# A 3-layer cross- and self-attention kernel with experts: first loads laid out by use, maxima written where TensorE turns them, a new order

## The chip, the cores and the metric

The kernel runs on 8 cores of one Trainium2 chip, each with the same program on its own part of the rows; no core speaks to another. The time is device microseconds of the slowest core, from the runs of one compiled program. Each core has TensorE (PE), VectorE (DVE), ScalarE (ACT), GpSimd (POOL) and SyncE (SP), which here only starts DMAs. Lower is better.

## What is computed

Two decoders follow one another on x, 4 batches of 512 rows of 128 features. Layer 0 is cross attention to a context of 154 rows with a mask of keys, and a layer norm. Layer 1 is causal self attention, layer 2 cross attention to the same context without a mask, each with residual and layer norm; then come 8 experts of width 512 of which each row takes two, and a last layer norm. All attentions have 16 heads of 8 features:

```
scores = einsum('bhqd,bhkd->bhqk', q, k) / sqrt(8)
attn   = softmax(scores); out = einsum('bhqk,bhkd->bqhd', attn, v) @ Wo + bo
x      = layernorm(x + out)
```

## The kernel before

**Tiling.** A core has one batch and every second row of it. Layer 0 is done for all 512 rows of the batch (the second layer needs them as keys), the other layers for its own 256. The work is cut in six units (LAYER, ROWS): 0 and 1 are layer 0 with 256 rows each, 2 and 3 are layer 1, 4 and 5 layer 2, with 128 rows each. The 16 heads go in four groups of four; a head of a group has a strip of 32 partitions. In a strip lie 8 rows of the high part of q, 8 and 8 more for the parts that make the product of two fp32r factors exact, one row for the mask (MASK_ROW) and one or two for the row's maximum (MAX_ROW).

**Steps.** A projection ("proj", L871 on TensorE) is split by ScalarE (L427) and VectorE (L660) in a high and a low part, and picked into strips by products with 0/1 matrices `select` ("q stack", "k stack", L899). The select matrices are made at the start from a pattern and a mask of strips, by VectorE (make_select, L649) and ScalarE (L433). "a" are the scores with queries on partitions (L949), only there so that VectorE can take each row's negative maximum (L690). "cut" (L692 to L706, VectorE) splits a group's maxima into a part rounded to fp32r, written with a cast at row MAX_ROW of the strips, and the rest, written at MAX_ROW + 1 with a subtraction. "max" turns that tile on TensorE (L967) by a product with the fp32r identity, and VectorE adds it to q_stack (L713). "b" are the scores with keys on partitions, from which the maximum is now already subtracted (L983, L990), ScalarE takes the exponential (L482), "av" multiplies by V (L1010). Then "o", "turn", "turn back", "y" (output matrix), "norm" (its square root on GpSimd), and for the experts "h", "out", "acc". "spin" are products of zeros on TensorE in a bank that nobody reads; the first number is how many, the second only makes the word unique.

**Order.** ORDER_TEXT is one list of steps. Every engine goes through it and does its own share of each step, in that order, waiting on counting semaphores. So an engine's queue is strictly in the order of the text, and a step that waits holds all behind it on that engine. The steps in EMPTIED use two PSUM banks in turn ("job banks", take_job_bank): a step waits until the job two places before it has been emptied. Scores a use two banks of their own, and b two.

**The start.** SP starts the loads: ctx_t, the query and key weights of layer 0, the first half of x_t, consts (identity, four patterns, small columns; 327 KB), the second half of x_t; it waits for consts, and goes on with the other weights, x0, rows, w, masks, and those of the experts. ACT starts two small ones, cols and the mask of keys. GpSimd clears k_ctx, k_tail and k_self (L530 to L532), VectorE clears max_parts, v_ctx, v_self (L619, L633 to L635) and sets the columns of ones (set_ones, L626, L630). TensorE spins 8 times ahead of the list (WARM_UP).

Of the kernel before, what the change touches and what calls it, by code (L numbers as in the profile page):

```python
# [40 lines left out]
MASK_ROW, MAX_ROW = 3 * HD, 3 * HD + 1  # L41

# [15 lines left out]
def tiles(u):  # L58
    return ROWS[u] // P
# [48 lines left out]
WARM_UP = 8  # L108
# [15 lines left out]
CUT_SLOTS = 2  # L124
# [17 lines left out]
av.2.0 av.2.1 cut.2.3 a.3.0.3 a.3.0.1 max.2.3 av.2.2 a.3.1.2 a.3.0.2 b.2.3.0 a.3.0.0 a.3.1.3 b.2.3.1 cut.3.0 a.3.1.1
v.self1 max.3.0 a.3.1.0 av.2.3 o.2 b.3.0.0 cut.3.1 max.3.1 k_stack.self1.1 b.3.1.0 b.3.0.1 turn.2 spin.1.24 a.3.3.2
a.3.3.0 turn_back.2 b.3.1.1 a.3.2.0 y.2 b.3.0.2 a.3.3.3 a.3.2.1 b.3.1.2 b.3.0.3 a.3.3.1 b.3.1.3 av.3.0 norm.2 cut.3.3
a.3.2.2 max.3.3 a.3.2.3 proj.q.4 av.3.1 cut.3.2 b.3.3.0 max.3.2 q_stack.4.0 b.3.2.0 b.3.3.1 a.4.0.1 a.4.0.0 b.3.2.1
a.4.1.0 b.3.3.2 cut.4.0 a.4.1.1 b.3.2.2 max.4.0 a.4.2.0 a.4.3.1 b.3.3.3 b.3.2.3 cut.4.1 a.4.3.0 a.4.2.1 max.4.1
b.4.0.0 av.3.2 cut.4.3 cut.4.2 max.4.2 b.4.0.1 av.3.3 o.3 max.4.3 b.4.1.0 b.4.2.0 av.4.0 b.4.1.1 turn.3 b.4.3.0
b.4.2.1 av.4.1 turn_back.3 b.4.3.1 av.4.2 y.3 av.4.3 o.4 spin.1.20 turn.4 spin.3.3 turn_back.4 norm.3 y.4 proj.q.5
spin.7.10 norm.4 q_stack.5.0 h.0.1 a.5.2.0 a.5.1.0 h.0.2 a.5.2.1 a.5.3.0 a.5.0.1 h.0.0 cut.5.2 a.5.0.0 h.0.3 cut.5.0
a.5.1.1 a.5.3.1 max.5.0 out.0.2 max.5.2 logits.0 b.5.0.0 b.5.2.0 cut.5.3 out.0.3 cut.5.1 max.5.3 out.0.1 b.5.0.1  # L150
top_two.0 max.5.1 b.5.3.0 b.5.2.1 av.5.0 b.5.3.1 b.5.1.0 share.0 out.0.0 share_turn.0 b.5.1.1 b2.0 h.0.4 acc.0.0
# [30 lines left out]
CLEARED = {"ctx0": 2, "self0": 3, "self1": 3, "ctx2": 2}  # L182

def build(nc, ins, out):
    ctx = ExitStack()
    with ctx:
# [13 lines left out]
        consts = sb("consts", [P, 5 * P + 2 + E + GH])  # L200
        masks = sb("masks", [P, 4 * P])
        ident = consts[:, 0:P]
        one_q, one_k = consts[:, 5 * P:5 * P + 1], consts[:, 5 * P + 1:5 * P + 2]
        expert_no = consts[:, 5 * P + 2:5 * P + 2 + E]
        own_strip = consts[:, 5 * P + 2 + E:5 * P + 2 + E + GH]
# [5 lines left out]
        w = sb("w", [P, 4 * NL, P])  # L211
        cols = sb("cols", [P, 5 * NL + E * FC])
# [17 lines left out]
        x_t = [sb("x0_t", [P, S]), sb("x1_t", [P, S]), sb("x2_t", [P, OWN]), sb("x3_t", [P, OWN])]  # L230
        ctx_t = sb("ctx_t", [P, CTX_COLS])
# [955 lines left out]
```

## Time and profile before

| what | us |
|---|---|
| three runs: median (lowest to highest) | 158.44 (158.1 to 159.0) |
| the profiled execution, its own time | 158.08 |
| its span on the slowest core (6), first to last instruction | 156.2 |
| spans of the eight cores | 153.3 to 156.2 |
| TensorE busy, share of the span | 141.4, 91% |
| VectorE | 100.2, 64% |
| ScalarE | 86.4, 55% |
| GpSimd | 29.9, 19% |

The busy time of TensorE is modelled at its ends and some of it overlaps. A product of fp32 operands stands as two records of TensorE. Lines are those of the kernel before.

### The profile page before, as it was taken

What the parts mean: (1) busy time and instruction counts of PE and PEld (TensorE: products, weight loads), DVE (VectorE), ACT (ScalarE), POOL (GpSimd) and SP (SyncE); (2) the same over time, 40 slices, a digit from 0 to 9 for tenths busy, and PEclk for the clock granted to TensorE, in tenths of its full rate; (3) what the DMA queues carried; (4) which work ended last, traced back from release to release, by engine and by line L of the source; (5) the groups of instructions that cost most, each with busy time, mean ns of one, the idle gap of its engine ahead of it and who ended that gap; (6) DMA issues with size and microseconds to landing.
All of it is one profiled execution on the core that took longest, in us unless ns stands there. A gap on an engine that the chain in (4) does not pass through costs nothing.

```text
span 156.2 us, 3488 instructions; the slowest of 8 cores (153.3 to 156.2 us)
## 1 busy us (share of the span) xinstructions
PE 141.4 (91%) x1259; PEld 110.6 (71%) x1263; DVE 100.2 (64%) x329; ACT 86.4 (55%) x213; POOL 29.9 (19%) x46
## 2 busy tenths in 40 slices
PE   6869979999999999889989999988999998989990
PEld 2346659666656568666778798854889798989880
DVE  6893998894637988568789647235376543266253
ACT  3165725765678524671585376542896665368250
POOL 8960450000120021200001200013204100242001
PEclk9977995999999999999999999999999999999999
DMA  3559999800000000000000000000000000000000
GB/s 88 138 96 262 361 328 273 228 25 0 4 0 0 4 0 0 0 6 0 0 0 4 0 4 0 0 4 0 4 2 2 0 4 0 0 17 4 0 0 17
DMA packets 4657, 7.33 MB, mean 47 GB/s; under 512 B 665, under 2 KB 2082, under 8 KB 4642
## 3 DMA queue, kind: packets, MB, share of 16 engines
q1 hardware_dynamic: 4496, 7.10, 15.7%
q8 instruction: 10, 0.16, 0.4%
q10 hardware_dynamic: 146, 0.02, 0.1%
q14 instruction: 5, 0.04, 0.1%
HBM read 6.99 MB, written 0.13 MB: 46 GB/s over the span
## 4 chain that ended last, share of the span: by engine, by line
PE 61%; DVE 14%; issue 10%; ACT 6%; DMA 4%; POOL 3%; SPq 1%; POOLq 0%; DVEq 0%
PE bank L1010 10%; PE bank L949 9%; PE bank L990 9%; PE bank L899 5%; PE bank L1069 5%; PE bank L1087 4%; DMA consts<-in_consts 4%; PE bank L967 2%; PE bank L956 2%; DVE neg_max L690 2%; PE bank L1039 2%; PE bank L1106 2%; PE bank L993 2%; PE bank L885 2%; PE bank L983 1%
## 5 line engine op out<-in xcount | busy, mean ns | idle before, releaser
L482 ACT ACTIVATE probs<-bank 128x512 f32<-128x512 f32 (+2 forms) x64 | 32.3, 530 | 25.7 <-PE bank L993 13.6
L690 DVE TENSOR_REDUCE neg_max<-bank 128x2 f32<-128x308 f32 (+3 forms) x64 | 36.2, 594 | 9.4 <-PE bank L949 5.9
L574 POOL TENSOR_TENSOR rstd<-var_eps,minus_half 128x1 f32<-128x1 f32 (+1 forms) x6 | 3.6, 607 | 75.0 <-DVE var_eps L754 75.0
L1069 PE MATMUL bank<-x_t,w 128*128 128x128 f32 x128 | 17.0, 279 | 0.2 <-ACT v_self L518 0.2
L1069 PEld LDWEIGHTS bank<-x_t,w 128*128 128x128 f32 x128 | 15.3, 191 | 0.9 <-issue 0.6
L949 PE MATMUL bank<-k_ctx,q_stack 128*128 128x462 f32 (+2 forms) x48 | 15.2, 373 | 0.7 <-DVE neg_max L690 0.5
L990 PE MATMUL bank<-q_stack,k_self 128*128 128x128 f32 x96 | 15.3, 284 | 0.0
L990 PEld LDWEIGHTS bank<-q_stack,k_self 128*128 128x128 f32 x96 | 13.3, 193 | 0.9 <-issue 0.4
L990 PE MATMUL bank<-q_stack,k_ctx 128*128 128x256 f32 (+1 forms) x64 | 12.6, 310 | 0.4 <-ACT probs L482 0.2
L1010 PE MATMUL bank<-probs,v_ctx 128*32 128x256 f32 (+1 forms) x256 | 12.9, 330 | 0.0
L518 ACT ACTIVATE v_self<-bank,cols 128x128 f32<-128x128 f32 x32 | 9.1, 376 | 5.8 <-PE bank L1069 5.8
L713 DVE TENSOR_TENSOR q_stack<-bank,q_stack 128x128 fp32r<-128x128 f32 (+1 forms) x24 | 7.9, 330 | 6.8 <-PE bank L967 6.8
L1106 PE MATMUL bank<-warm 128*128 128x512 bf16 x29 | 11.0, 509 | 1.3 <-DVE warm L610 1.2
L949 PE MATMUL bank<-k_self,q_stack 128*128 128x512 f32 x24 | 11.1, 480 | 0.7 <-DVE k_self L676 0.4
L518 ACT ACTIVATE hidden_own<-bank,cols 128x128 f32<-128x128 f32 x32 | 9.0, 376 | 4.0 <-PE bank L1069 4.0
L990 PEld LDWEIGHTS bank<-q_stack,k_ctx 128*128 128x128 f32 x64 | 9.3, 199 | 2.6 <-DVE q_stack L713 1.5
L949 PEld LDWEIGHTS bank<-k_ctx,q_stack 128*128 128x128 f32 x48 | 8.7, 201 | 2.6 <-issue 1.5
L967 PE MATMUL bank<-ident_r,max_parts 128*128 128x128 f32 x32 | 8.0, 291 | 1.2 <-DVE max_parts L706 1.1
L993 PE MATMUL bank<-causal,ident 128*128 128x256 bf16 x32 | 9.1, 284 | 0.0
L1010 PEld LDWEIGHTS bank<-probs,v_ctx 128*32 128x32 f32 x256 | 6.7, 109 | 3.0 <-issue 0.2
L1087 PE MATMUL bank<-w,hidden_own 128*128 128x128 f32 x64 | 8.6, 279 | 0.0
L1087 PE MATMUL bank<-w,v_self 128*128 128x128 f32 x64 | 8.5, 278 | 0.0
(136 smaller groups left out, 251.7 us busy)
## 6 DMA issues: line engine op xcount, KB each, us to landing
w<-in_e_w SPq DMA_DIRECT2D x1, 2048.0 KB, 12.4
rows<-in_rows SPq DMA_DIRECT2D x1, 704.0 KB, 7.9
w<-in_w SPq DMA_DIRECT2D x1, 512.0 KB, 8.8
consts<-in_consts SPq DMA_DIRECT2D x1, 327.0 KB, 5.5
w<-in_w SPq DMA_DIRECT2D x2, 128.0 KB, 3.4
x_t<-in_x_t SPq DMA_DIRECT2D x2, 128.0 KB, 5.3
x<-in_x SPq DMA_DIRECT2D x1, 256.0 KB, 5.8
masks<-in_masks SPq DMA_DIRECT2D x1, 256.0 KB, 9.1
```

What stands on the lines that cost most here:

```text
L482: act.activation(probs[slot % PROB_SLOTS][:, at:at + wide], bank[B_BANKS[nth_b[step[1:]] % 2]][:, 0:wide], ACT.Exp, scale=SCALE).then_inc( ...
L518: last = act.activation(hidden[e][:, c, :], job(step)[:, c * P:(c + 1) * P], ACT.Gelu, bias=cols[:, 5 * NL + n:5 * NL + n + 1])
L690: dve.tensor_reduce(to, src, AX.X, ALU.max, negate=True).then_inc(done["a_taken"], 1)
L713: dve.tensor_tensor(q, job(step)[:, 0:ROWS[u]], q.bitcast(F32), ALU.add).then_inc(done["max_added"], 1)
L949: last = pe.matmul(dst[:, at:at + heads * nk], q_stack[u][:, g, t * P:(t + 1) * P], key_rows(u)[:, g, j:j + heads, 0:nk], start=at == 0, s ...
L967: last = pe.matmul(dst[:, t * P:(t + 1) * P], max_parts[NTH["cut", u, g] % CUT_SLOTS][:, t, :], ident_r[:, :], start=True, stop=True)
L990: last = pe.matmul(to, key_rows(u)[:, g, j, c * P:(c + 1) * P], q_stack[u][:, g, :], start=i == 0 and c == 0, stop=not masked, skip_group_ ...
L993: last = pe.matmul(dst[:, (i + 1) * wide - 2 * P:(i + 1) * wide], ident16[:, :], causal[:, 2 * P:], start=False, stop=True, skip_group_che ...
L1010: last = pe.matmul(bank[AV_BANK][strip(j), m * nq:(m + 1) * nq], v_of(u, c)[:, GH * g + j, :], slot[:, at:at + nq], start=g == 0 and c == ...
L1069: last = pe.matmul(dst[:, c * P:(c + 1) * P], w1[:, e, c * P:(c + 1) * P], x_t[NL][:, P * t:P * (t + 1)], start=True, stop=True)
L1087: last = pe.matmul(out_at(t, e), hidden[e][:, c, :], w2[:, FC * e + c, :], start=c == 0, stop=c == FC - 1)
L1106: pe.matmul(bank[SPIN_BANK][:, :], warm[:, 0:P], warm[:, :], start=True, stop=True, skip_group_check=True)
```

## The change

The loads of the first steps are laid out in the order of their use, each with its weights beside it: `first` (context and key weight), `patterns` (the 0/1 patterns as bytes), `second` (half the queries and their weight), `x_rest`, `third` (the context's tail rows by strip, value and output weight), `ident`. The small columns go with `cols` on ACT's queue. SP then waits for x_rest, not consts, and w and masks come ahead of x0 and rows. Of the four select matrices VectorE makes three and ScalarE one (for queries). The maxima are written by the reduction itself, as fp32r, into the tile that TensorE turns; the second part and the step "cut" are gone, and there are seven such tiles, cleared by GpSimd, which also takes over clearing v_ctx and v_self; k_self is cleared behind the tails of ctx0. `scaled` shares its memory with `y`. The order is another one: the same steps without the 24 cuts, 17 spins in the list where there were 25, and 6 ahead of it where there were 8.

```diff
-WARM_UP = 8
+WARM_UP = 6
-CUT_SLOTS = 2
+MAX_SLOTS = 7
...
-proj.k.ctx0 spin.3.13 proj.q.0 k_stack.ctx0.1 spin.3.16 q_stack.0.1 spin.1.23 k_stack.ctx0.0 a.0.3.1 q_stack.0.0
-a.0.2.1 proj.q.1 a.0.0.0 v.ctx0 a.0.0.1 q_stack.1.0 a.0.0.2 spin.1.17 a.0.3.0 a.0.1.2 q_stack.1.1 cut.0.0 a.0.2.2
-a.0.3.2 max.0.0 a.1.3.2 a.1.2.2 b.0.0.0 cut.0.3 a.0.1.1 a.0.2.0 max.0.3 b.0.0.1 a.0.1.0 proj.k.ctx2 a.1.0.2 b.0.3.0
...
-o.0 b.1.0.0 max.1.2 turn.0 b.1.2.0 b.1.0.1 max.1.3 a.1.1.0 turn_back.0 b.1.3.0 b.1.0.2 cut.1.1 y.0 b.1.3.1 max.1.1
-b.1.2.1 av.1.0 b.1.1.0 spin.2.19 norm.0 b.1.3.2 b.1.2.2 spin.2.22 proj.q.2 proj.k.self0 b.1.1.1 spin.1.25 q_stack.2.0
...
+proj.k.ctx0 spin.3.11 proj.q.0 proj.q.1 spin.1.17 q_stack.0.0 k_stack.ctx0.0 k_stack.ctx0.1 spin.2.16 a.0.1.0 v.ctx0
+a.0.0.0 q_stack.0.1 a.0.1.2 a.0.0.2 a.0.0.1 proj.k.ctx2 a.0.1.1 q_stack.1.1 a.0.2.0 v.ctx2 max.0.0 a.0.3.0 a.0.2.2
+b.0.0.0 a.0.3.1 a.0.2.1 max.0.1 q_stack.1.0 b.0.0.1 a.0.3.2 a.1.3.0 b.0.1.0 max.0.2 a.1.0.0 b.0.0.2 max.0.3 a.1.1.0
...
+max.1.1 a.1.3.1 max.1.0 av.0.3 o.0 b.1.0.0 b.1.1.0 a.1.2.0 turn.0 a.1.3.2 b.1.0.1 a.1.2.2 b.1.1.1 turn_back.0 b.1.0.2
+max.1.3 a.1.2.1 b.1.1.2 y.0 b.1.3.0 av.1.0 max.1.2 b.1.3.1 av.1.1 norm.0 b.1.3.2 b.1.2.0 proj.q.2 proj.k.self0 b.1.2.1
...
-CLEARED = {"ctx0": 2, "self0": 3, "self1": 3, "ctx2": 2}
+CLEARED = {"ctx0": 2, "self0": 5, "self1": 5, "ctx2": 2}
...
+                sp.dma_start(first[:, :], ins["first"]).then_inc(first_in, 16)
+                sp.dma_start(patterns[:, :], ins["patterns"]).then_inc(patterns_in, 16)
+                sp.dma_start(second[:, :], ins["second"]).then_inc(second_in, 16)
+                sp.dma_start(x_rest[:, :], ins["x_rest"]).then_inc(x_late, 16)
+                sp.dma_start(third[:, :], ins["third"]).then_inc(third_in, 16)
+                sp.dma_start(ident[:, :], ins["ident"]).then_inc(ident_in, 16)
+                sp.wait_ge(x_late, 16)
+                sp.dma_start(w[:, :, :], ins["w"]).then_inc(late_w, 16)
+                sp.dma_start(masks[:, :], ins["masks"]).then_inc(mask_in, 16)
                 sp.dma_start(x0[:, :, :], ins["x"].rearrange("(t p) d -> p t d", p=P)).then_inc(xres_in, 16)
...
                 pool.memset(k_ctx[:, :, :, :].bitcast(F32), 0.0).then_inc(cleared, 1)
                 pool.memset(k_tail[:, :, :, :].bitcast(F32), 0.0).then_inc(cleared, 1)
-                pool.memset(k_self[:, :, :, :].bitcast(F32), 0.0).then_inc(cleared, 1)
+                pool.memset(v_ctx["ctx0"][:, :, :, :], 0.0).then_inc(v_cleared, 1)
+                for c in range(MAX_SLOTS):
+                    pool.memset(neg_max[c][:, :, :].bitcast(F32), 0.0).then_inc(max_cleared, 1)
                 pool.memset(minus_half[:, :], -0.5).then_inc(cleared, 1)
                 pool.memset(euler[:, :, :], float(np.e)).then_inc(cleared, 1)
+                pool.memset(v_self[:, :, :, :], 0.0).then_inc(v_cleared, 1)
+                pool.memset(v_ctx["ctx2"][:, :, :, :], 0.0).then_inc(v_cleared, 1)
...
+                pool.wait_ge(cleared, 4)
                 keep_tails(LAST_PART["ctx0"])
+                pool.memset(k_self[:, :, :, :].bitcast(F32), 0.0).then_inc(cleared, 1)
...
                     if step == ("proj", "k", "ctx0"):
-                        make_select("q", 0)
                         make_select("q", 1)
                     if step == ("proj", "q", 0):
-                        dve.tensor_copy(ident_r[:, :], ident).then_inc(exact_ready, 1)
+                        dve.wait_ge(v_cleared, 1)
+                        set_ones("ctx0")
+                        dve.wait_ge(ident_in, 16)
+                        dve.tensor_copy(ident_r[:, :], ident[:, :]).then_inc(exact_ready, 1)
...
-                    to = neg_max[u][:, t:t + len(item), GH * g + j:GH * g + j + heads]
+                    slot = by_max.index((u, g))
+                    at = MAX_ROW + STRIP * j
+                    to = neg_max[slot % MAX_SLOTS][:, t:t + len(item), at:at + STRIP * (heads - 1) + 1:STRIP]
...
                     wait(dve, "a_ready", step)
+                    if NTH[step] == 1:
+                        dve.wait_ge(max_cleared, MAX_SLOTS)
+                    if n == 0 and slot >= MAX_SLOTS:
+                        wait(dve, "max_ready", ("max", *by_max[slot - MAX_SLOTS]))
                     dve.tensor_reduce(to, src, AX.X, ALU.max, negate=True).then_inc(done["a_taken"], 1)
-
-                def cut_max(step):
...
-                    dve.tensor_copy(hi, m).then_inc(done["cut_step"], 1)
-                    wait(dve, "cut_step", step)
-                    dve.tensor_tensor(p[:, 0:nt, MAX_ROW + 1:P:STRIP], m, hi.bitcast(F32), ALU.subtract).then_inc(done["cut_done"], 1)
```

## Rows read from the trace of the kernel before

**Rows 1.** The cores: span and mean granted TensorE clock.

```profile
core 3: 153.3 us, clock 0.994
core 6: 156.2 us, clock 0.978
```

**Rows 2.** Stretches of core 6: length, busy us (instructions) by engine, clock, DMA.

```profile
14.00:30.00 16.00, 14.29 (x84) 11.21 (x85) 14.54 (x45) 9.69 (x32) 4.08 (x9) 0.89 1.00 309
...
36.00:46.00 10.00, 9.05 (x70) 6.12 (x63) 5.11 (x20) 6.77 (x15) 1.62 (x3) 1.00 0.01 2
...
76.00:104.00 28.00, 27.58 (x364) 23.17 (x366) 17.64 (x54) 16.64 (x33) 1.48 (x3) 1.00 0.01 2
104.00:111.00 7.00, 5.78 (x38) 3.76 (x36) 2.93 (x13) 2.45 (x6) 2.92 (x6) 1.00 0.00 0
```

Engines stand as PE, PE's weight loads, DVE, ACT, POOL; clock is the granted share.

**Rows 3.** The chain of waits of core 6: start, length, what.

```profile
2.11 5.54 DMA consts<-in_consts
...
9.05 0.42 PE bank L899 x2
...
10.24 1.39 PE bank L1106 x3
...
19.80 1.15 DVE max_parts L704
20.98 0.39 DVE max_parts L706
21.41 0.44 PE bank L967 x2
```

**Rows 4.** The timeline of core 6, first 20 us: start, length, instruction.

```profile
6.62 0.40 DVE L630 MEMSET v_ctx<- 32x2 f32 x8
6.86 0.70 PE L885 MATMUL bank<-x_t,w 128*128 128x256 f32 x2 [0.26 <-DMA x_t<-in_x_t]
...
7.67 0.69 DVE L649 TENSOR_TENSOR select_k<-consts 128x512 fp32r<-128x512 f32 x1 [0.31 <-DMA consts<-in_consts]
...
8.85 0.45 ACT L427 ACTIVATE q_parts<-bank,cols 128x256 fp32r<-128x256 f32 x1
...
9.77 0.48 DVE L660 SCALAR_TENSOR_TENSOR q_parts<-bank,cols,q_parts 128x256 fp32r<-128x256 f32 x1
...
14.01 0.48 PE L949 MATMUL bank<-k_ctx,q_stack 128*128 128x462 f32 x1
...
14.12 1.12 DVE L676 TENSOR_SCALAR k_ctx<-bank,consts 32x320 fp32r<-32x320 f32 x2 [2.57 <-PE bank L902]
...
15.27 1.19 DVE L690 TENSOR_REDUCE neg_max<-bank 128x3 f32<-128x462 f32 x2
...
19.65 1.27 POOL L564 TENSOR_TENSOR x<-x,rows 128x512 f32<-128x512 f32 x1
```

**Rows 5.** The cast of the identity: core 0's two rows, then core 6's.

```profile
3.37 6.93 POOL L532 MEMSET k_self<- 128x8192 f32 x1
...
9.78 0.68 DVE L667 CAST ident_r<-consts 128x128 fp32r<-128x128 f32 x1
...
10.17 0.22 DVE L667 CAST ident_r<-consts 128x128 fp32r<-128x128 f32 x1
```

**Rows 6.** Groups by shape, core 6: the cut: busy us, mean ns, idle before.

```profile
L706 DVE TENSOR_TENSOR max_parts<-neg_max,max_parts 128x4 fp32r<-128x4 f32 x16 | 3.3, 205 | 0.5
...
L704 DVE CAST max_parts<-neg_max 128x4 fp32r<-128x4 f32 x16 | 2.6, 165 | 0.1
```

**Rows 7.** DMA issues of core 6: KB each, median us from issue to landing.

```profile
w<-in_w SPq DMA_DIRECT2D x1, 512.0 KB, 8.8
consts<-in_consts SPq DMA_DIRECT2D x1, 327.0 KB, 5.5
...
ctx_t<-in_ctx_t SPq DMA_DIRECT2D x1, 128.0 KB, 2.5
```

**Rows 8.** Core 6, the spins (L1106) alone, by stretch.

```profile
36.00:46.00 10.00, 1.14 (x4) 0.33 (x5) 1.00 0.01 2
```

More of the change, by code:

```diff
@@ L142 @@
[L142 to L151, printed above, removed]
@@ new lines @@
+a.5.2.1 a.5.0.0 h.0.1 a.5.0.1 h.0.0 out.0.2 max.5.0 out.0.1 logits.0 b.5.0.0 max.5.1 out.0.0 b.5.1.0 out.0.3 top_two.0
+b.5.0.1 max.5.3 max.5.2 b.5.1.1 av.5.0 b.5.3.0 b.5.2.0 share.0 av.5.1 b.5.3.1 share_turn.0 b.5.2.1 b2.0 h.0.4 acc.0.0
+av.5.2 acc.0.1 acc.0.2 h.0.5 acc.0.3 av.5.3 out.0.4 o.5 h.0.6 turn.5 out.0.5 turn_back.5 h.0.7 y.5 out.0.6 out.0.7
+norm.5 acc.0.4 acc.0.5 h.1.4 acc.0.6 acc.0.7 h.1.1 end.0 last.0 logits.1 out.1.4 h.1.0 out.1.1 h.1.3 top_two.1 out.1.0
+h.1.2 share.1 h.1.6 out.1.3 share_turn.1 out.1.2 b2.1 h.1.5 acc.1.0 h.1.7 acc.1.1 acc.1.2 out.1.6 acc.1.3 acc.1.4
@@ L156 @@
+out.1.5 out.1.7 acc.1.5 acc.1.6 acc.1.7 end.1 last.1
 """
@@ L197, in per_unit @@
                     two[u % 2][:, 0:per_row * ROWS[u]].rearrange(view, d=P) for u in range(UNITS)]
-        consts = sb("consts", [P, 5 * P + 2 + E + GH])
+        first = sb("first", [P, KCTX + P])
+        second = sb("second", [P, 2 * P + P])
+        third = sb("third", [P, GH * STRIP + 2 * P])
+        x_rest = sb("x_rest", [P, 2 * P])
+        patterns = sb("patterns", [P, 4 * P], U8)
+        ident = sb("ident", [P, P])
         masks = sb("masks", [P, 4 * P])
[L202 to L205, printed above, removed]
         ident_r = sb("ident_r", [P, P], F32R)
@@ L258, in build @@
         z = per_unit("z", 1, "p (t d) -> p t d")
[L259 removed]
+        scaled = [y[u][:, 0, :] for u in range(UNITS)]
         stats = [sb(f"stats{u}", [P, tiles(u), 6]) for u in range(UNITS)]
@@ L333, in parts_of, with weight, rows_of_queries, source_of_values @@
             return q_parts[key] if what == "q" else k_parts[key]
-        def source_of_keys(key):
-            return {"ctx0": ctx_t, "ctx2": ctx_t, "self0": x_t[1][:, 0:2 * P], "self1": x_t[1][:, 2 * P:S]}[key]
+        def weight(l, n):
+            if l == 0:
+                return (second[:, 2 * P:3 * P], first[:, KCTX:KCTX + P], third[:, GH * STRIP:GH * STRIP + P],
+                        third[:, GH * STRIP + P:GH * STRIP + 2 * P])[n]
+            return w[:, 4 * (l - 1) + n, :]
+        def rows_of_queries(u):
+            if LAYER[u] == 0:
+                return (second, x_rest)[u][:, 0:2 * P]
+            return x_t[LAYER[u]][:, ROW0[u]:ROW0[u] + ROWS[u]]
+        def source_of_keys(key):
+            return {"ctx0": first, "ctx2": first, "self0": x_t[1][:, 0:2 * P], "self1": x_t[1][:, 2 * P:S]}[key]
+        def source_of_values(key, t):
+            if key[0] == "c":
+                return (first, third)[t][:, 0:P]
+            return source_of_keys(key)[:, t * P:(t + 1) * P]
         def strip(j):
@@ L355, in pattern @@
         def pattern(what, half):
-            at = P * (1 + 2 * (what == "k") + half)
-            return consts[:, at:at + P]
+            at = P * (2 * (what == "k") + half)
+            return patterns[:, at:at + P]
         def b_at(u, n):
@@ L380, in build @@
         by_probs = [s[1:3] for s in ORDER if kind(s) == "b" and s[3] == 0]
-        by_cut = [s[1:] for s in ORDER if kind(s) == "cut"]
+        by_max = [s[1:3] for s in ORDER if kind(s) == "a" and s[3] == 0]
         nth_a = {s[1:]: i for i, s in enumerate(s for s in ORDER if kind(s) == "a")}
@@ L617, in _, with make_select @@
                 dve.memset(low_row[:, :], LOW).then_inc(key_masks, 1)
-                for c in range(CUT_SLOTS):
-                    dve.memset(max_parts[c][:, :, :].bitcast(F32), 0.0).then_inc(max_cleared, 1)
+                def make_select(what, half):
+                    shape = [P, G, P]
+                    every = pattern(what, half).rearrange("p (o n) -> p o n", o=1).to_broadcast(shape)
+                    strips = own_strip.rearrange("p (g o) -> p g o", o=1).to_broadcast(shape)
+                    dve.tensor_tensor(select[what, half][:, :, :], every, strips, ALU.mult).then_inc(picked[what], 1)
                 def set_ones(key):
@@ L961, in turn_max @@
                     _, u, g = step
-                    wait(pe, "cut_done", ("cut", u, g))
+                    wait(pe, "a_taken", LAST_A[u, g])
                     if NTH[step] == 1:
```

167 lines of the change are left out of this document (74 added, 93 removed).

## The prediction, on record before the changed kernel was seen

> **What bounds the kernel now.** I began with the cores, because the slowest sets the time. Core 3 ends after 153.3 us and core 6 after 156.2, with the same instructions and mean granted clocks of 0.994 and 0.978 [rows 1]. So 2.9 us of the time is clock and hand-over, and I read core 6. Next, the busy time by stretch. From 14 to 30 us VectorE is busy 14.54 of 16 us and TensorE 14.29, at a mean granted clock of 0.89; from 76 to 104 TensorE is busy 27.58 of 28 and VectorE 17.64 [rows 2]. So there are two regimes: up to about 30 us VectorE (the maxima) and TensorE both run almost full, and behind that TensorE alone decides, apart from the edges between layers (36 to 46, 104 to 111), where it idles 0.95 and 1.22 us and spins as well. Last, the chain of waits. It starts with the load of consts, 5.54 us from 2.11; the first pick of keys is at 9.05; and at 19.80 the cut of the first maxima is on it with 1.15 and 0.39 us before TensorE can turn them [rows 3].
>
> A measurement of this kernel tells a change from none at about 0.5%, 0.8 us.
>
> **Part 1, the first loads.** Before, what starts the picks is consts: 327 KB, the fourth transfer of the queue, with 711 KB up to its end, landed at 7.65 (2.11 + 5.54) [rows 3, 7]. After, picks need the patterns (64 KB, second) and the columns. Up to the patterns' end the queue has moved 208 KB. Bounds: ctx_t, 128 KB, landed 2.5 us after 0.74 [rows 7], so not before 3.2; x_t was in for the projection at 6.86 after 384 KB [rows 4], so not after that. I take 4.6, nearer the first by bytes. VectorE then makes the two halves for keys, 0.69 us each [rows 4], to 6.0; their input is bytes instead of f32, which no row shows. I bound it by no difference and by twice that duration, and take no difference, because the instruction writes the same 512 elements; at twice, +1.4 us falls into a wait for the queries. The mask row and the low part of the keys follow, two short ones, to about 6.7.
>
> The queries now set the pace. `second` ends at 400 KB, as x_t did at 384, so 6.9. Projection to 7.5, high part on ScalarE 0.45 to 8.0, low part on VectorE 0.48 to 8.5 [rows 4]. Behind it on VectorE lie the ones for ctx0, now moved here (0.40 and a few more [rows 4]), to 9.0, and the cast of the identity. The identity ends at 784 KB; with consts' 711 KB at 7.65 I put it at 7.8, not late. The cast took 0.22 us on core 6, but 0.68 on core 0, from 9.78, until the clearing of k_self ended on GpSimd at 10.30 [rows 5]. GpSimd now clears nine tiles more beside it: at k_self's 0.85 ns an element [rows 5], v_ctx is done at 4.3, the seven maxima tiles at 6.2, v_self at 8.2, the second v_ctx at 9.1. I take the cast as done at 9.3; 9.0 to 9.9 are its ends. The low part of the second queries, whose projection now comes first on TensorE, ends at 9.8, and it frees the bank that the first pick of keys needs. A pick of two groups takes 1.19 us (9.05 to 10.24) [rows 3], the strips on VectorE 1.12 [rows 4]: first strips to 12.1, second to 13.3. So VectorE begins the maxima at 13.3 instead of 15.27, 2.0 us earlier, and TensorE its first score at 12.6 (two spins behind the picks) instead of 14.01, 1.4 us earlier [rows 4].
>
> What cast and clearing do to each other is told as a rule by the Trainium skill, "SBUF — State Buffer", section "SBUF: two separate sides": VectorE in a two-port mode and GpSimd share a port pair under an exclusive lock, and the loser "fully blocks". By that rule, work of this kind beside the 6.93 us clearing of k_self could stall for all of it; core 0 agrees as far as it goes, its cast ended with the clearing.
>
> The clearing of k_self moves behind the tails of ctx0, to about 14.6 to 21.5. In that time VectorE reads PSUM in nearly everything, and the cast is past, since the strips that start the clearing lie behind it. Causal, x0 and beta_bo come on GpSimd behind k_self, near 24.6; the first residual is past 35, so I cost this at nothing. If the residual came before 24.6, it would wait the difference.
>
> On SP, the 512 KB of w moves ahead of masks, x0 and rows, and is issued when x_rest has landed, about 7.2. Before, it took 8.8 us behind more than a MB [rows 7]; with 256 KB and itself to move I put it at 12 (11 to 16). The keys of ctx2 reach TensorE seventeenth in the order, about 15, so nothing waits.
>
> **Part 2, no cuts.** Removed: 24 casts and 24 subtractions. A pair costs 0.165 + 0.205 = 0.37 us [rows 6]; the first cost 1.57 (19.80 to 21.37 in the chain), because its cast stood beside the addition to x0 on GpSimd, 1.27 us from 19.65 [rows 3, 4]. Four pairs lie before 30 us: 1.57 + 3 x 0.37 = 2.7 us off VectorE's full stretch. The other 20, 7.4 us, are where TensorE decides; I take nothing for them. The maxima write with a step of 128 bytes, and as fp32r; a row for this is the cut itself, which wrote so at 165 ns for 4 elements, so I bound it between nothing and 0.05 us each and take nothing. Seven slots for 24 groups: nothing waits, as the turn seven groups back is long done.
>
> **Part 3, the order.** Same products; spins fall from 33 to 23. In 36 to 46 four spins fill 1.14 us, and 0.95 is idle [rows 2, 8]: 2.1 us without work, at the edge to the first self layer. The new order has no spin there but six b, two av and two maxima turns between turn back and the next projection. I take 1.2 of the 2.1 (ends 0 and 2.1). At 104 to 111 the chain is the same one of turn, back, y, norm, and has nine spins for eleven: nothing.
>
> **The sum.** VectorE could reach the state of 30 us earlier by 2.0 + 2.7 = 4.7. TensorE can by 1.4 plus its idle time there, 16 - 14.29 = 1.7, so 3.1. The smaller counts, 3.1, and the edge adds 1.2: 4.3 us. The profiled execution took 158.08 (span 156.2 and 1.9 around it): 153.8. The median of the runs is 0.36 higher: **154.1 us**.
>
> **Rivals.**
> 1. The lead is partly lost once TensorE alone decides: its busy 14.29 of 16 in 14 to 30 says that little is left there. Then TensorE's 1.4 of start remain and 0.7 of its 1.7 idle: 2.1, 156.3 us. For it: what the new order does with its waits at 36 to 46 no row can tell. Against: the first cut alone kept the chain for 1.5 us [rows 3]. Chance 0.17.
> 2. More is gained. Core 6 had a low clock (1.2 instead of 2.4 GHz) for 16 x 0.11 x 2 = 3.5 us of 14 to 30 [rows 2]. If every core stays warm as core 3 did, 2.9 / 2 = 1.5 us per stretch goes too [rows 1], and the edge gives 2.1: 4.3 + 1.5 + 0.9 = 6.7, 151.7 us. Against: fewer spins early. Chance 0.13.
> 3. No change: the new order adds waits behind 30 us. The idle of one edge more for each of three edges, 3 x 1.2, undoes the gain but 0.7: 157.7 us. Chance 0.07.
> 4. Slower: the clock. With ten spins fewer, TensorE has idle time before 12 us and at edges; if the granted clock then falls for further stretches, each costs 1.5 us by cores 3 and 6. It decides from three more stretches on; with four, 4 x 1.5 - 4.3 = +1.7, 160.2 us. Against it: the granted clock is 1.00 in every stretch shown from 36 us on [rows 2]. Chance 0.05.
> 5. The change does not do what it says: byte patterns at twice the time on VectorE and ScalarE, the cast blocked to 9.9, the loads no earlier; the start then gains nothing and the cuts, bound by TensorE, 0.5: 158.0 us. Chance 0.03.
> My forecast, 153 to 155.5, has the other 0.55.
>
> The range takes in rivals 1 and 2: 151.6 to 157.2. Left out are 3, 4 and 5, 0.15, and the tails of the others. Faster by over 0.5%: 0.55 + 0.17 + 0.13 = 0.85. Within: rival 3 and 5 mostly, 0.09. Slower: 0.06.
>
> **What would show it.** In the new profile: patterns landed near 4.6 and the second queries' low part at 9.8; the cast of the identity up to 0.9 us long, ended with a clearing on GpSimd; first score near 12.6, first maximum near 13.3; no row of a cut; VectorE busy less by about 10 us; TensorE between 36 and 46 without spins and with under 0.9 us idle; w in by 12 with no wait of TensorE on it. If the first maximum comes at 13.3 and the end is not earlier, part 3 is wrong; if it comes at 15, part 1 is.

## The result and the profile after

The changed kernel takes 152.22 us (median of 4 runs, 151.84 to 152.85), the kernel before 158.37 (4 runs, 158.1 to 159.0): a ratio of 0.9609 with a 95% interval of 0.9582 to 0.9635, so 6.15 us less where 4.3 were forecast. The profiled execution took 151.89 us; its slowest core is now core 5, with a span of 150.1.

The cores of the changed kernel, span and mean granted clock:

```profile
core 1: 148.3 us, clock 1.000
...
core 5: 150.1 us, clock 0.989
...
core 6: 148.4 us, clock 1.000
```

Six of eight cores end within 0.2 us of 148.4; core 0 takes 149.5 and core 5 1.8 us more than core 1. Before, the spread was 2.9 us [rows 1]. Some runs of a kernel were disturbed and took longer; the ratios leave these out, the medians and the highest times do not. The stretches of core 5, in the columns of [rows 2]:

```profile
14.00:30.00 16.00, 15.81 (x123) 11.35 (x122) 12.48 (x37) 11.19 (x36) 11.04 (x10) 1.00 0.96 286
...
36.00:46.00 10.00, 9.00 (x87) 5.96 (x86) 5.88 (x20) 6.90 (x14) 1.62 (x3) 1.00 0.00 0
76.00:104.00 28.00, 26.33 (x339) 21.11 (x339) 13.49 (x43) 15.31 (x33) 4.39 (x9) 1.00 0.01 1
104.00:111.00 7.00, 6.50 (x55) 6.06 (x54) 3.30 (x8) 5.70 (x18) 0.00 (x0) 1.00 0.00 1
```

From 14 to 30 us TensorE is now busy 15.81 of 16 us (14.29 before) and VectorE 12.48 (14.54), and the granted clock is 1.00 instead of 0.89. VectorE's full regime is gone: TensorE alone decides from the first maxima on. Over the whole span VectorE fell from 100.2 to 88.1 us.

The start is read in the timeline of core 5 (start, length, instruction, in brackets the idle time before it and what ended it):

```profile
3.83 1.29 DVE L649 TENSOR_TENSOR select_k<-patterns,cols 128x512 fp32r<-128x512 uint8 x2 [2.15 <-DMA patterns<-in_patterns]
...
7.40 0.98 PE L896 MATMUL bank<-second 128*128 128x256 f32 x2 [2.32 <-DMA second<-in_second]
...
8.93 0.48 DVE L678 SCALAR_TENSOR_TENSOR q_parts<-bank,cols,q_parts 128x256 fp32r<-128x256 f32 x1 [2.70 <-ACT q_parts L447]
...
9.84 0.23 DVE L687 CAST ident_r<-ident 128x128 fp32r<-128x128 f32 x1
9.98 0.48 DVE L678 SCALAR_TENSOR_TENSOR q_parts<-bank,cols,q_parts 128x256 fp32r<-128x256 f32 x1
...
13.26 0.56 PE L960 MATMUL bank<-k_ctx,q_stack 128*128 128x462 f32 x1
...
14.29 2.88 DVE L717 TENSOR_REDUCE neg_max<-bank 128x3 fp32r<-128x462 f32 x5
...
15.82 6.94 POOL L581 MEMSET k_self<- 128x8192 f32 x1
```

The patterns landed at 3.83, and the two halves for keys took 1.29 us together, 0.65 each, against 0.69 from f32 [rows 4]. TensorE then waited 2.32 us for `second`, which landed at 7.40; the low part of the second queries ended at 10.46, the first score began at 13.26 and the first maximum at 14.29. The clearing of k_self stands beside the maxima, which read PSUM, and holds nobody up. The chain that ended last begins with the same two steps, start and length:

```profile
1.64 5.72 DMA second<-in_second
7.40 1.84 PE bank L896 x4
...
14.29 1.20 DVE neg_max L717 x2
```

On core 1 `second` was in earlier, and the cast of the identity ran beside a clearing on GpSimd:

```profile
7.83 0.95 POOL L558 MEMSET v_ctx<- 128x1024 f32 x1
7.84 1.01 DVE L687 CAST ident_r<-ident 128x128 fp32r<-128x128 f32 x1
```

It took 1.01 us, to 8.85, instead of 0.23, and ended 0.07 us behind the clearing. Its low part of the second queries was over at 8.85, and its first maximum began at 12.5. Two groups complete the picture, the maxima (busy us, mean ns, idle before) and two issues on SP's queue (KB, us to landing):

```profile
L717 DVE TENSOR_REDUCE neg_max<-bank 128x2 fp32r<-128x308 f32 (+3 forms) x64 | 36.4, 595 | 13.3 <-PE bank L960 9.5
```

```profile
w<-in_w SPq DMA_DIRECT2D x1, 512.0 KB, 5.8
...
second<-in_second SPq DMA_DIRECT2D x1, 192.0 KB, 5.7
```

The maxima cost 36.4 us as before (36.2): writing with a step of 128 bytes as fp32r is free. w, issued at 7.76, was in at 13.6, later than the 12 of the forecast but inside its bounds, and TensorE has no wait on it.

**Where the 6.1 us of the span came from.** I take two marks that stand in every version, the first maximum and norm.0, the step that closes the first unit of the first layer:

| stretch | before, core 6 | after, core 5 | gain |
|---|---|---|---|
| to the first maximum | 15.3 | 14.3 | 1.0 |
| first maximum to norm.0 | 28.5 | 24.8 | 3.7 |
| norm.0 to the end | 112.4 | 111.0 | 1.4 |

Before, core 3, whose clock stayed high there, needed 26.9 from the first maximum to norm.0; after, all eight cores need 24.8.

The second mark stands at one place in the order, and not behind the same work: the new order has one more av ahead of norm.0 (av.1.1). On core 5 it is this row:

```profile
37.81 1.07 PE L1021 MATMUL bank<-probs,v_ctx 128*32 128x256 f32 x16
```

So some 1.1 of the 1.4 us behind norm.0 were moved ahead of it, and what was saved lies almost wholly ahead of it.

### The profile page after: what moved, and what is told of

Its sections match the earlier page's. It is cut to its first block, busy times and chain, and to the rows that moved or that the text cites. A ratio compares the mean times of both kernels' runs of the same rounds, so it can differ in the third digit from the quotient of the medians.

```text
span 150.1 us, 3425 instructions; the slowest of 8 cores (148.3 to 150.1 us)
## 1 busy us (share of the span) xinstructions
PE 136.1 (91%) x1253; PEld 107.3 (71%) x1253; DVE 88.1 (59%) x276; ACT 86.8 (58%) x213; POOL 35.1 (23%) x56
## 4 chain that ended last, share of the span: by engine, by line
PE 58%; DVE 15%; issue 11%; ACT 5%; POOL 4%; DMA 4%; SPq 1%; POOLq 0%; DVEq 0%
PE bank L1021 10%; PE bank L1001 9%; PE bank L960 9%; PE bank L1080 6%; PE bank L910 6%; DMA second<-in_second 4%; DVE neg_max L717 4%; PE bank L1098 3%; PE bank L896 2%; POOL exps L615 2%; PE bank L1004 2%; ACT v_self L538 2%; PE bank L967 2%; POOL rstd L599 2%; PE bank L978 2%
## 5 line engine op out<-in xcount | busy, mean ns | idle before, releaser
L717 DVE TENSOR_REDUCE neg_max<-bank 128x2 fp32r<-128x308 f32 (+3 forms) x64 | 36.4, 595 | 13.3 <-PE bank L960 9.5
L1021 PE MATMUL bank<-probs,v_ctx 128*32 128x256 f32 (+1 forms) x256 | 13.5, 331 | 0.0
L1001 PE MATMUL bank<-q_stack,k_ctx 128*128 128x256 f32 (+1 forms) x64 | 11.7, 292 | 0.2 <-DVE q_stack L724 0.2
L960 PEld LDWEIGHTS bank<-k_ctx,q_stack 128*128 128x128 f32 x48 | 8.1, 189 | 2.9 <-DVE neg_max L717 1.9
L1117 PE MATMUL bank<-warm 128*128 128x512 bf16 x23 | 8.0, 457 | 1.2 <-DVE warm L635 1.2
L462 ACT ACTIVATE q_stack<-bank,cols 128x512 fp32r<-128x512 f32 x8 | 5.5, 690 | 5.5 <-PE bank L910 5.5
```

Source lines behind the costliest of these rows:

```text
L717: dve.tensor_reduce(to, src, AX.X, ALU.max, negate=True).then_inc(done["a_taken"], 1)
L960: last = pe.matmul(dst[:, at:at + heads * nk], q_stack[u][:, g, t * P:(t + 1) * P], key_rows(u)[:, g, j:j + heads, 0:nk], start=at == 0, s ...
L1001: last = pe.matmul(to, key_rows(u)[:, g, j, c * P:(c + 1) * P], q_stack[u][:, g, :], start=i == 0 and c == 0, stop=not masked, skip_group_ ...
L1021: last = pe.matmul(bank[AV_BANK][strip(j), m * nq:(m + 1) * nq], v_of(u, c)[:, GH * g + j, :], slot[:, at:at + nq], start=g == 0 and c == ...
L1117: pe.matmul(bank[SPIN_BANK][:, :], warm[:, 0:P], warm[:, :], start=True, stop=True, skip_group_check=True)
```

## Experiments

Each kernel is named by what it holds of the change. Times and ratios stand against runs of the kernel before on the same chip (157.8 to 158.2 us).

**1. Direct maxima alone.** The kernel before with the maxima written into the tile that is turned, and the old order without its cuts. To make room, two pairs of tiles share memory.

```diff
-                    to = neg_max[u][:, t:t + len(item), GH * g + j:GH * g + j + heads]
+                    to = neg_max[slot % MAX_SLOTS][:, t:t + len(item), at:at + STRIP * (heads - 1) + 1:STRIP]
...
-q_stack.1.1 cut.0.0 a.0.2.2
+q_stack.1.1 a.0.2.2
```

> The kernel before with the maxima written straight into the tile that TensorE turns: seven tiles cleared by GpSimd behind k_self, no cuts, loads and order (less the cuts) as before. Theory 1, VectorE and the blocked first cut hold the time up to 30 us: 2.7 us come off VectorE there, of which TensorE can take its 1.7 us of idle time, and the second stretch at the low clock (1.5 us) goes too: 155.5 us. Rival, the order makes the gain and cuts lie under TensorE: at least 157.5 us.

Measured: 156.73 us (155.39 to 169.85, 10 runs), ratio 0.9897 (0.9864 to 0.9929); spans 152.5 to 155.0. The gain, 1.6 us by the ratio and 1.1 by the medians, lies between the two. The fastest core gained only 0.8 us on the fastest of before (153.3), 0.4 ahead of norm.0 and 0.4 behind it. So the cuts' own work was worth 0.8, not the 2.7 that the sum took off VectorE; the slowest core gained 1.2 (156.2 to 155.0); experiment 6 looks for the reason.

**2. The first loads alone.** The changed kernel with the second part and the old order put back, seven tiles for the cuts.

```diff
+                def cut_max(step):
...
-WARM_UP = 6
+WARM_UP = 8
...
-proj.k.ctx0 spin.3.11 proj.q.0 proj.q.1 spin.1.17 q_stack.0.0
+proj.k.ctx0 spin.3.13 proj.q.0 k_stack.ctx0.1 spin.3.16 q_stack.0.1
```

> The changed kernel with the order, the spins and the cuts of before: only loads, select matrices and clearing are new. Theory 1: the start gives 1.0 to 1.4 us: 157.2 us. Rival, with the old order, which picks keys before the second queries, the start gives more, as nothing but the patterns holds the picks: 156 us.

Measured: 158.8 us (10 runs), ratio 1.0061 (1.0041 to 1.0081): slower by 0.6%, outside both expectations. The start did come, the first maximum at 12.4 to 12.6 on all eight cores. The timeline of core 6 shows what ate it:

```profile
13.98 6.93 POOL L584 MEMSET k_self<- 128x8192 f32 x1
...
17.60 3.34 DVE L728 CAST max_parts<-neg_max 128x8 fp32r<-128x8 f32 x1
```

The first cut's cast, of 8 elements to a row, stood until the clearing ended at 20.91. The clearing of k_self had moved to where the cuts are; the prediction costed that move at nothing, rightly only because the cuts were gone.

**3. First loads and new order, with the second part.** Each cut right behind the last scores of its group, seven tiles.

```diff
+                def cut_max(step):
...
-a.0.2.0 v.ctx2 max.0.0
+a.0.2.0 cut.0.0 v.ctx2 max.0.0
```

> The changed kernel with the second part back: cuts right behind the last scores of each group, seven cut tiles. Theory 1: VectorE has 24 x 0.37 us more, of which those up to 30 us (8 x 0.37 = 3 us, no blocked one) show in part: 154.3 us. Rival, cuts lie under TensorE: 152.5 us.

Measured: 163.69 us (4 runs), ratio 1.0352 (1.03 to 1.0404). Both expectations failed. Core 6:

```profile
14.00 6.93 POOL L584 MEMSET k_self<- 128x8192 f32 x1
15.38 5.58 DVE L728 CAST max_parts<-neg_max 128x8 fp32r<-128x8 f32 x1
```

And its waits of TensorE (us in total, times, longest):

```profile
PE bank L951 <- DVE k_parts_ctx L681: 5.7, 1, 5.7
```

One blocked cast cost TensorE 5.7 us, because the keys of ctx2 stood behind it on VectorE. Norm.0 comes at 46.7, 9.4 us later than on core 1 of the changed kernel, and that wait is 5.7 of it. From the first maximum to norm.0 the stretches are, on core 6 here and on core 1 of the changed kernel:

```profile
12.47:46.69 34.22, 26.79 (x206) 19.96 (x205) 27.80 (x74) 16.59 (x46) 11.77 (x11) 0.85 0.45 129
...
12.45:37.25 24.80, 24.24 (x205) 17.14 (x204) 19.15 (x58) 16.47 (x46) 11.76 (x11) 1.00 0.61 179
```

The same products took TensorE 2.5 us more, at a mean granted clock of 0.85 instead of 1.00. The last 1.2 us, and what is lost behind norm.0 (114.0 us on most cores and 115.6 on core 6, against 111.0), I put down to 24 cuts in an order that was made without them; no run separates it.

**4. The order alone, twice.** The kernel before with the new order, four tiles for the cuts, and each cut once right behind its last scores and once right ahead of its turn.

```diff
-a.0.2.0 v.ctx2 max.0.0
+a.0.2.0 cut.0.0 v.ctx2 max.0.0
```

> The kernel before with the new order and its spins, each cut put right behind the last scores of its group, four cut tiles cleared by GpSimd; loads and second part as before. Theory 1: the order is made for an early start and a free VectorE, alone it gives the edge of 36 to 46 us at most: 157 us. Rival, the order makes the gain: 154.5 us or less.

Measured: 162.6 us (160.35 to 163.07, 4 runs), ratio 1.021 (1.012 to 1.0301). Both wrong: the new order is a loss with cuts in it. Norm.0 to the end takes 114.4 us on three cores and 115.4 to 115.6 on the others, against 112.4 before.

```diff
-a.0.2.0 v.ctx2 max.0.0
+a.0.2.0 v.ctx2 cut.0.0 max.0.0
```

> As the kernel before with the new order alone, but each cut stands right ahead of its turn (max) in the list instead of right behind the last scores of its group. Theory: it was the place of the cuts that lost the time there, each early cut holding up maxima that TensorE waited for; the order then gives what it can with cuts: 157 us or less. Rival, the order's short way from last scores to turn has no room for a pair of 0.4 us on VectorE wherever it stands: 160 us or more.

Measured: 182.02 us (180.84 to 184.64), ratio 1.1529 (1.1451 to 1.1606): slower, as the rival said, and by far more than it said. Core 6's waits of TensorE, and its stretches:

```profile
PE bank L967 <- DVE max_parts L706: 16.3, 17, 1.9
```

```profile
30.00:36.00 6.00, 4.87 (x27) 3.21 (x27) 2.61 (x8) 1.83 (x4) 0.00 (x0) 0.50 0.58 160
...
104.00:111.00 7.00, 7.00 (x35) 6.69 (x34) 1.58 (x5) 3.30 (x6) 0.01 (x1) 0.50 0.00 0
```

A cut right ahead of its turn makes TensorE wait for VectorE, 17 times, 16.3 us in all. A pair of 0.37 us thus cost TensorE 0.96 us each time, on average, by where it stood in the order. In both stretches above the clock of core 6 is at its lower level throughout. All eight cores have such stretches, but not the same ones: core 2 gets through 104 to 111 at 1.00.

```profile
104.00:111.00 7.00, 6.70 (x77) 5.72 (x75) 3.08 (x12) 4.45 (x8) 0.00 (x0) 1.00 0.01 2
```

That the waits brought the clock down is likely but not shown, and how much of the other 8 to 10 us is the clock I did not separate.

**5. Two parts at a time.** First loads and direct maxima with the old order:

```diff
-WARM_UP = 6
+WARM_UP = 8
...
-proj.k.ctx0 spin.3.11 proj.q.0 proj.q.1 spin.1.17 q_stack.0.0
+proj.k.ctx0 spin.3.13 proj.q.0 k_stack.ctx0.1 spin.3.16 q_stack.0.1
```

> The changed kernel with the order and spins of before (without cuts). Theory 1: start and VectorE's stretch without the edges: 154.3 us. Rival, the order makes the gain: 156.5 us or more.

Measured: 153.59 us (153.5 to 153.66), ratio 0.9734 (0.9708 to 0.976), as my theory had it. First maximum at 12.4 on all cores, 26.5 us to norm.0 on six of them, spans 150.8 to 151.9. Against the changed kernel the order is therefore worth 2.5 us on an undisturbed core (150.8 to 148.3) and 2.0 by the ratios. These are the stretches from the first maximum to norm.0, the last 6 us of it, and from norm.0 to the end, on core 0 here and then on core 1 of the changed kernel:

```profile
12.45:38.92 26.47, 24.65 (x193) 17.49 (x195) 19.53 (x59) 16.86 (x47) 11.74 (x11) 1.00 0.64 189
32.92:38.92 6.00, 5.17 (x43) 3.38 (x42) 4.11 (x16) 4.00 (x8) 0.71 (x1) 1.00 0.01 3
38.92:150.80 111.88, 102.79 (x1026) 85.10 (x1028) 62.30 (x187) 63.02 (x153) 15.19 (x27) 1.00 0.01 3
...
12.45:37.25 24.80, 24.24 (x205) 17.14 (x204) 19.15 (x58) 16.47 (x46) 11.76 (x11) 1.00 0.61 179
31.25:37.25 6.00, 5.62 (x56) 3.68 (x55) 5.14 (x19) 3.68 (x8) 0.71 (x1) 1.00 0.01 3
37.25:148.30 111.05, 101.11 (x1009) 83.75 (x1009) 62.25 (x187) 63.44 (x153) 15.09 (x27) 1.00 0.01 3
```

The old order's stretch holds one spin of 0.38 us, in its last 6 us; the new one holds none. So TensorE's time without work between the marks falls from 2.2 to 0.6 us, and 0.8 of these 1.6 us lie in the last 6, the edge. Behind norm.0 its idle time does not fall (9.1 and 9.9 us). There is a price at the other end: here the first maximum begins at 12.45 on every core, with the first product of the queries at 5.8 to 6.4; in the changed kernel, whose order puts both query projections ahead of the keys, it begins at 12.5 to 14.3, with that product at 5.5 to 7.4. The rival of experiment 2 had named this. Whether the old order would have taken up a load as late as 7.4 no run shows. Direct maxima and the new order with the old loads:

```diff
-WARM_UP = 8
+WARM_UP = 6
...
-proj.k.ctx0 spin.3.13 proj.q.0 k_stack.ctx0.1 spin.3.16 q_stack.0.1
+proj.k.ctx0 spin.3.11 proj.q.0 proj.q.1 spin.1.17 q_stack.0.0
```

> The kernel before with direct maxima and the new order and spins, loads as before. Theory 1: all but the start, so 1.0 to 1.5 us over the changed kernel: 153.5 us. Rival, the new order needs the second queries early, which stand behind consts here: 155 us.

Measured: 156.37 us (154.59 to 156.58), ratio 0.988 (0.9812 to 0.9948). Its cores:

```profile
core 2: 150.1 us, clock 1.000
...
core 6: 154.5 us, clock 0.948
```

Core 2, with a first maximum at 14.2 and a full clock, ends at 150.1, as core 5 of the changed kernel does; the others have theirs at 15.1 to 15.7 and core 6 loses 3.1 us more at its lower clock (4.4 later at the end, 1.3 later at the start). A late start goes with two losses: its own 0.9 to 1.5 us, and 0.9 to 1.6 more up to norm.0 (25.8 to 26.5 us instead of 24.9). On cores 0, 6 and 7 another 1.1 to 1.6 us is lost behind norm.0; on core 6 the clock is 0.89 in 112 to 128. That the later start brought the clock down is argued from the eight cores, not tested. If so, that is a second link between the parts, beside the clearing of k_self.

**6. The first cut and GpSimd.** Before, the first cut's cast took 1.23 us on core 6, beside the addition to x0 [rows 3, 4]. Here that addition waits for the fourth exponential.

```diff
                 pool.wait_ge(xres_in, 16 * 2)
+                wait(pool, "p_ready", [s for s in ORDER if kind(s) == "b"][3])
```

> The kernel before; GpSimd's addition to x0 waits until ScalarE has taken the fourth exponential, so that it no longer stands beside the first cut. Theory (cast and GpSimd's instruction block each other): the first cast falls from 1.2 to 0.3 us or less on every core, TensorE no longer idles 1.1 us there, and cores that had a second low-clock stretch behind 20 us lose it: 156.0 us. Rival (the first cast is long for another reason, or the clock falls anyway): 158 us and the stretch stays.

Measured: 158.3 us (157.16 to 163.81), ratio 1.0013 (0.998 to 1.0045): no change. The mechanism was there all the same. Core 4, timeline:

```profile
18.44 0.17 DVE L705 CAST max_parts<-neg_max 128x8 fp32r<-128x8 f32 x1
20.60 0.17 DVE L705 CAST max_parts<-neg_max 128x8 fp32r<-128x8 f32 x1
24.02 1.27 POOL L565 TENSOR_TENSOR x<-x,rows 128x512 f32<-128x512 f32 x1 [5.94 <-ACT probs L482]
24.60 0.72 DVE L705 CAST max_parts<-neg_max 128x8 fp32r<-128x8 f32 x1
```

The first two cuts took 0.17 each, and now the third stood for 0.72, until the addition ended at 25.29: the block moved with the addition. (Only on core 5 did the first still take 0.53, beside another cast on GpSimd.) The clock is read in the stretch from 20 to 26 us. Before, the cores fall into two kinds, here core 4 (a cut that took 0.94 us) and core 5 (0.62 us):

```profile
20.00:26.00 6.00, 5.17 (x23) 4.34 (x23) 5.40 (x22) 1.89 (x5) 2.94 (x5) 0.75 1.00 299
...
20.00:26.00 6.00, 5.65 (x30) 4.34 (x30) 5.81 (x27) 3.01 (x9) 0.62 (x2) 1.00 0.99 285
```

Cores 0, 2, 4 and 6, whose first or second cut stood for 0.94 to 1.25 us, show 0.72 to 0.81 there; the other four show 1.00. With the addition later, all eight show 1.00, and so they do with direct maxima alone (1.) and after. Cores 2 to 4 then ended at 153.6 to 153.8. But cores 0, 1, 6 and 7 began their scores on a low clock (first maximum at 14.7 to 15.7) and took 155.2 to 156.6. (Core 1 before had 0.16 for its first cut, and a low clock of 0.60 ahead of it, in 14 to 20: another cold start.) So the blocked cut is shown as the cause on core 2, which began alike both times (first maximum at 14.1 and 14.0): without the block the clock stays, and the way from the first maximum to norm.0 falls from 28.6 us to 27.3. Core 4 went the same way (28.1 to 27.3), but also began 0.9 us earlier. On cores 0 and 6 it is only likely, since here their clock was low earlier (0.72 and 0.59 in 14 to 20). Taking the block away alone gained nothing for the slowest core, since a late, slow start took its place.

**7. k_self cleared early.** The changed kernel, with the clearing ahead of v_self. (In the kernel before it stood still earlier, from 3.37.)

```diff
+                pool.memset(k_self[:, :, :, :].bitcast(F32), 0.0).then_inc(cleared, 1)
                 pool.memset(v_self[:, :, :, :], 0.0).then_inc(v_cleared, 1)
...
                 keep_tails(LAST_PART["ctx0"])
-                pool.memset(k_self[:, :, :, :].bitcast(F32), 0.0).then_inc(cleared, 1)
```

> The changed kernel with k_self cleared by GpSimd ahead of v_self, from about 6.1 to 13.1 us, instead of behind the tails. Theory (an exclusive lock held for the whole instruction): VectorE's cast of the identity, due at 8 to 10 us, stands until 13.1 on every core, and the maxima begin 3 to 4 us later: 155.5 us. Rival (the two only share, or the cast waits for a short part): 152.3 us.

Measured: 160.37 us (159.18 to 160.66), ratio 1.0174 (1.0138 to 1.0211). The direction is my theory's, the size is not: slower than the kernel before. Core 6:

```profile
6.08 6.93 POOL L557 MEMSET k_self<- 128x8192 f32 x1
7.72 8.02 DVE L687 CAST ident_r<-ident 128x128 fp32r<-128x128 f32 x1
12.95 1.81 POOL L558 MEMSET v_self<- 128x2048 f32 x1
14.69 0.96 POOL L559 MEMSET v_ctx<- 128x1024 f32 x1
```

And core 1, whose clearings lie at the same times:

```profile
7.46 5.62 DVE L687 CAST ident_r<-ident 128x128 fp32r<-128x128 f32 x1
```

On seven cores the cast ended with the clearing that it met (13.0 to 13.1), after 4.5 to 5.7 us for a work of 0.23. On core 6 alone it ended with the last of three that followed one another (15.65), after 8.02. Why that core differs is open. The first maximum came at 18.2, on core 6 at 20.8. On core 1 that is 5.7 us later than in the changed kernel, and not the 3 to 4 expected, since there TensorE stood for 5.3 us and then made its picks at a granted clock of 0.50. Against this place, some 8 to 9 us hang on where the clearing stands, and the change holds it only as a line further down.

**8. Patterns as f32.** The same layout with 256 KB instead of 64, kept in the experts' memory.

```diff
-        patterns = sb("patterns", [P, 4 * P], U8)
+        patterns = hidden_own[:, 0].rearrange("p c n -> p (c n)")
...
-        pick = np.zeros((4, P, P), np.uint8)
+        pick = np.zeros((4, P, P), np.float32)
```

> The changed kernel with the patterns as f32, 256 KB for 64, in memory that the experts use later; all else the same. Theory: 192 KB more ahead of the queries, at the 250 GB/s or so that the first burst moves, are 0.8 us: 153.0 us. Rival, the queries' load hides it (a gap of the queue takes it up): 152.2 us.

Measured: 154.83 us (152.75 to 155.64), ratio 0.9701 (0.9623 to 0.9779), spans 148.3 to 153.5 in a profiled execution of 155.31. Three cores lose little or nothing (148.3, 148.7, 149.6); core 6, with its first maximum at 15.7, takes 153.5. By the ratios the 192 KB more cost 1.5 us, where 0.8 was expected, with a wide spread; the largest loss is on the core whose loads come last.

**9. No spins.** The changed kernel without the 17 spins (eight steps) in the order; the six ahead of it stay.

```diff
-proj.k.ctx0 spin.3.11 proj.q.0 proj.q.1 spin.1.17 q_stack.0.0
+proj.k.ctx0 proj.q.0 proj.q.1 q_stack.0.0
```

> The changed kernel without the 17 spins in the list (the 6 ahead of it stay). Theory: they hold the clock at the start and at the edges; without them cores show low-clock stretches of about 3.4 us, 1.5 us each: 153.7 us. Rival, they only fill waits: 152.0 us, granted clocks as in the changed kernel.

Measured: 156.15 us (155.84 to 156.32), ratio 0.9863 (0.982 to 0.9906): the spins are worth 3.9 us, more than twice the 1.5 that I had expected. The cores' clocks fell to 0.934 to 0.978. Core 3:

```profile
14.00:30.00 16.00, 15.59 (x107) 12.36 (x110) 11.80 (x35) 10.86 (x35) 11.05 (x10) 0.86 0.96 273
...
96.00:112.00 16.00, 12.66 (x103) 10.72 (x96) 7.13 (x22) 7.76 (x22) 2.92 (x6) 0.79 0.00 1
```

On core 3 both places that had spins lose the clock, the start and the last edge between layers. The prediction took the edge at 104 to 111 as nothing either way; without its spins it is where core 3 loses most.

**10. The cast later.** The changed kernel, with the cast of the identity behind the low part of the second queries.

```diff
-                        dve.tensor_copy(ident_r[:, :], ident[:, :]).then_inc(exact_ready, 1)
+                    if step == ("proj", "q", 1):
+                        dve.wait_ge(ident_in, 16)
+                        dve.tensor_copy(ident_r[:, :], ident[:, :]).then_inc(exact_ready, 1)
```

> The changed kernel with VectorE's cast of the identity put behind the low part of the second queries, so that clearing on GpSimd no longer holds that part up. Theory: the low part comes 0.2 (slowest core) to 1.0 us earlier and the first maximum with it: 151.9 us. Rival, the slowest core is held by its load of the queries alone: 152.2 us.

Measured: 151.79 us (151.26 to 152.94), ratio 0.9589 (0.9538 to 0.9641). The interval holds the changed kernel's 0.9609, so the two are not told apart. Some cores did start earlier (core 3's first maximum at 12.0, span 147.8), but core 2, at 13.6, ends at 149.5.

## Why the prediction was right, and where its sizes were off

The sign, the regime and the range were right: 152.22 lies in 151.6 to 157.2, but outside the 153 to 155.5 of the likeliest case, nearer to rival 2 (151.7), which had 0.13.

**What bounds the kernel.** It was right that VectorE and TensorE shared the limit up to 30 us and TensorE alone behind. It was too coarse in one point: 2.9 us between cores 3 and 6 [rows 1] were read as two cold stretches of 1.5. They are 1.3 us of later start (first maximum at 15.3 and 14.0) and 1.6 us of one stretch, from 28.5 to 26.9 up to norm.0. And the sum took TensorE's 14.29 us of busy time in 14 to 30 as given, though by rival 2's own reckoning 3.5 us of it ran at the lower clock: a term that the sum lacked, and that stood in a rival alone.

**Part 1, the start**: forecast 1.4 by TensorE and 2.0 by VectorE. Measured 1.0 on the slowest core and 1.5 on an undisturbed one (14.0 to 12.5). The patterns came earlier than forecast (3.83, not 4.6) and bytes cost the same, but neither counts, since the queries set the pace, as said. Core 5 got `second` at 7.40, not 6.9, and its two matmuls took 0.98 us instead of 0.70 [rows 4] at a mean clock of 0.88 in 0 to 14. That is 0.8 of the 1.0 us by which the first maximum came later than forecast (14.29, not 13.3). The cast had both fates named, 0.23 us on core 5 and 1.01 on core 1. The price of nothing for k_self's clearing held, and experiments 2, 3 and 7 show on what it hung. Experiment 7's cast was blocked outright, on seven cores to the end of the clearing that it met. The Trainium skill, "SBUF — State Buffer", section "SBUF: two separate sides", says that whoever starts first gets the port pair "for the whole instruction"; the trace agrees on those seven cores. On core 6 the measurement decides: 8.02 us, through two more clearings, where the rest of the first would have been 5.3.

**Part 2, the cuts**: the sum took 2.7 us off VectorE up to 30 us and nothing behind. The work itself was worth 0.4 there and 0.4 behind (experiment 1). What else the first cut cost was the block with GpSimd and, as far as experiment 6 shows it, the clock that fell behind it, up to 1.6 us on the slowest core; the prediction counted the block (1.57) but put the clock into a rival. Writes with a step cost nothing, as said. VectorE's busy time fell by 12.1 us where about 10 were forecast; its clearings of v_ctx and v_self had gone to GpSimd as well.

**Part 3, the order**: this is the mis-sized term. It was forecast at 1.2 us, all from one edge. With loads and maxima in place it is worth 2.5 us on an undisturbed core (experiment 5). The edge itself came out near the forecast: in 36 to 46 idle time and spins together fall from 2.1 us to 1.0, and in the last 6 us ahead of norm.0 from 1.2 to 0.4. The reason given for it was read wrong, though: the old order already had seven b, one av and one turn of maxima between turn back and the next projection, so what is new there is one av, one turn and one step of scores a for one b and the four spins. What the forecast left out lies ahead of the edge. TensorE's time without work from the first maximum on falls by another 0.8 us, and products that stood behind the first maximum, such as the second queries' projection (0.67 us in experiment 5), now fill a wait ahead of it. Behind norm.0 the forecast of nothing held: the 0.9 us there are what av.1.1, which moved ahead of the mark, takes with it.

**The sum** by stretch: up to norm.0 4.3 forecast and 4.7 measured on the slowest core, from other parts than thought (start 1.0, block and clock 1.6, cuts 0.4, order 1.7, with one av more done in that time). That these two totals lie so near is in part luck. Behind norm.0 nothing was forecast and 1.4 measured, 0.4 from the cuts and the rest that av. Rival 1, the lead partly lost, and rival 3, new waits, did not come. Rival 2 came by one of its two causes, the clock. Rival 4's price was real, though not its case: without the spins that the order kept the gain falls from 6.1 to 2.2 us (experiment 9).

**The parts do not add.** By their ratios the loads alone give +1.0 us, the order alone +3.3, the maxima alone -1.6; all three together give -6.2. The cause of the first is read from its trace (the clearing beside the cuts), and experiment 7 bears it out; that of the second is known only in part.

Left open: why `second` lands between 5.5 and 7.4 us on different cores; whether the later cast gains anything; how much of the order's gain is the place of its spins, and what it costs the slowest core that its start now follows `second`; and why one core's cast in experiment 7 waited through three clearings.

## What to carry to other kernels

When a diff holds three things, ask of each what the other two must hold for it: here the loads moved a long GpSimd clearing to a place that only the vanished cuts made free, and the new order was a loss with them. List for every moved GpSimd instruction, however harmless, the VectorE casts that will lie beside it and beside all that follow it without a gap. And split the difference between a slow and a fast core by marks (start, first stretch, rest) before calling it clock: nearly half of it was the start. A mark must stand behind the same work in both orders, or a step that moved across it looks like a gain.

## What the runs showed of the hardware

- A cast of f32 to fp32r in SBUF, 0.22 us by itself, that met a GpSimd clearing of 6.93 us ended with it on seven cores, after 4.5 to 5.7 us, and on one core only behind the two clearings that followed, after 8.02. Even a cast of 8 elements to a row stood for 5.58. Reductions that read PSUM ran beside the same clearing at their usual times (595 ns on average).
- Bytes as the input of a VectorE multiplication of 512 elements took 0.65 us against 0.69 from f32; reductions that wrote with a step of 128 bytes as fp32r took 595 ns on average against 594.
- On four cores of the kernel before, one cast that took 0.94 to 1.25 us instead of 0.16 goes with a granted clock of 0.72 to 0.81 in 20 to 26 us; on two of them the clock stayed at 1.00 when the block was taken away. In the order with late cuts core 6 had 0.50 throughout 30 to 36 and 104 to 111.
